# GpSimd's queue in the second node stage: the next chunk's x rows ahead of a finished chunk's scatter

## The edit

The code that brings in x rows becomes a function. It is called once ahead of the loop for chunk 0, and in turn c for chunk c+1 in place of chunk c; its wait becomes `added` = c for those rows. The scatters stand as they did.

```
+            def bring(c):
+                wait(gp, added, c - 1)
+                if c == C:
+                    ...
+                elif c % 2 == 0:
+                    gather(c)
+                else:
+                    gp.dma_start(xs[1][:, :, :], table[:, c // 2, :, :]).then_inc(x_loaded, 16)
+            bring(0)
             for c in range(C + 4):
-                if c <= C:
-                    wait(gp, added, c - 1)
-                    if c == C:
-                        ...
-                    elif c % 2 == 0:
-                        gather(c)
-                    else:
-                        gp.dma_start(xs[1][:, :, :], table[:, c // 2, :, :]).then_inc(x_loaded, 16)
+                if c < C:
+                    bring(c + 1)
                 if c >= 4:
                     scattered_chunk(gp, scattered, z_free, c - 4)
                 if 3 <= c < C + 3:
                     scatter_chunk(gp, B, "s_scatter", result, done, scattered, c - 3)
```

More of the change, by code:

```diff
@@ L2173, in gather @@
                       .then_inc(x_in[g], 16)
-            for c in range(C + 4):
-                if c <= C:
-                    wait(gp, added, c - 1)
-                    if c == C:
[L2178 to L2182, removed]
-                    elif c % 2 == 0:
-                        gather(c)
-                    else:
-                        gp.dma_start(xs[1][:, :, :], table[:, c // 2, :, :]).then_inc(x_loaded, 16)
+            def bring(c):
+                wait(gp, added, c - 1)
+                if c == C:
+                    for a in range(FIXED):
+                        wait(gp, x_in[a], 16 * (c // 2))
+                        gp.indirect_dma_start(out=xs[0][0:TH, a, :], out_offset=None, in_=B["x"],
+                                              in_offset=bass.IndirectOffsetOnAxis(ap=B["fix_x"][0:TH, a:a + 1], axis=0))\
+                          .then_inc(x_in[a], 16)
+                elif c % 2 == 0:
[3 more added lines that the diff above has]
+            bring(0)
+            for c in range(C + 4):
+                if c < C:
+                    bring(c + 1)
                 if c >= 4:
```

## The program it belongs to

```
row, col = (hyperedge_index[0], hyperedge_index[1])
out1 = prelu(hconv(x, W1, att1, b1, row, col), prelu_a)
out1 = hconv(out1, W2, att2, b2, row, col) + x
L0   = prelu(out1, prelu_a)
...
x = _layernorm(x + L0)                      # first norm
feat = concat([x[src], edge_attr])          # edge network
m    = gelu(feat @ W1 + b1) @ W2 + b2
agg  = segment_sum(m, dst)
h    = x + agg
x    = _layernorm(x + layernorm(h) * gamma + beta)
```

## The kernel as it stood

| | |
|---|---|
| median of 3 runs | 3764.25 us (3762.95 to 3766.64) |
| profiled execution: time, span | 3770.03 us, 3768.3 us |
| the stage, from its first x gather to its last result write | 2337.7 to 2855.7 us |
| busy in 2500 to 2600 us: PE, DVE, ACT, POOL | 75.68, 69.10, 70.82, 63.70 us |
| granted TensorE clock in 2500 to 2600 us | 0.74 |
| one x gather, one scatter by index (medians) | 972 ns, 992 ns |
| the plain load of an odd chunk, on POOL | 0.60 us |
| scatter, issue to landing (min, median, max) | 2.1, 2.3, 5.2 us |
| in 2400 to 2830 us: DVE L1555 waited for ACT L2090 | 114.7 us in 25 waits, longest 9.5 |
| in 2400 to 2830 us: ACT L2090 waited for PE L2069 | 95.7 us in 12 waits, longest 8.5 |
| start of the two additions L1555 after that of 2564.68 | 2578.38 and 2600.16 us, the latter after 8.89 us idle |

### Profiler output for the unedited kernel

One profiled execution on the slowest core, in us unless ns is written; L12 is line 12 of the kernel. 1 busy time (PEld: TensorE's weight loads), 2 busy tenths in 40 slices (PEclk: granted clock), 3 DMA queues, 4 the chain that ended last, 5 costly groups with the idle time before them and its releaser, 6 DMA issues. The chain is left out here.

```text
span 3768.3 us, 40353 instructions
## 1 busy us (share of the span) xinstructions
PE 1378.1 (37%) x4314; PEld 807.1 (21%) x4314; DVE 2845.9 (76%) x13000; ACT 1807.9 (48%) x7178; POOL 2343.7 (62%) x2412
## 2 busy tenths in 40 slices
PE   0011210003544635555500553777772441222231
PEld 0000100001223522222200221554451110222220
DVE  7875663645987968999978896766764888777875
ACT  0001223104872218888730784766764883354553
POOL 7756764766774537777710775456655772477776
PEclk9996555556777867777755775777775555555555
DMA  2213331024545634444303553344433441333332
GB/s 59 64 46 101 124 119 20 1 101 132 153 134 161 193 95 120 130 131 130 114 15 151 143 151 113 113 123 138 120 113 93 149 155 55 53 73 77 72 72 47
DMA packets 210231, 391.48 MB, mean 104 GB/s; under 512 B 52155, under 2 KB 133233, under 8 KB 208318
## 3 DMA queue, kind: packets, MB, share of 16 engines
q1 hardware_dynamic: 130270, 241.94, 19.0%
q0 software_dynamic: 77952, 140.46, 16.7%
q10 hardware_dynamic: 1888, 7.89, 0.6%
HBM read 216.57 MB, written 176.55 MB: 104 GB/s over the span
## 5 line engine op out<-in xcount | busy, mean ns | idle before, releaser
L1383 POOL DMA_INDIRECT big<-sums,s_dstart_i x392 | 376.5, 961 | 270.0 <-issue 138.3
L2208 POOL DMA_INDIRECT out_rows<-g_result,s_scatter x196 | 202.3, 1032 | 169.4 <-DVE g_result L1998 107.3
L2515 POOL DMA_INDIRECT v_y<-mixed,dst_start_i x196 | 188.5, 961 | 155.0 <-POOLq L970 89.7
L906 POOL DMA_INDIRECT gd_ring<-in_x,dst_gather x196 | 186.0, 949 | 99.1 <-issue 58.2
L2208 POOL DMA_INDIRECT out_rows<-v_result,d_scatter x196 | 196.9, 1005 | 77.0 <-issue 57.3
L1318 POOL DMA_INDIRECT back<-record,edge_of x196 | 191.6, 977 | 84.9 <-issue 54.9
L2250 POOL DMA_INDIRECT big<-mixed_m,src_start_i x196 | 188.7, 963 | 73.9 <-issue 59.4
L612 POOL DMA_INDIRECT big<-in_x,src_gather x196 | 190.8, 974 | 67.4 <-issue 61.2
L1072 POOL DMA_INDIRECT big<-hidden,src_start_i x196 | 188.0, 959 | 66.9 <-issue 57.3
L1075 POOL DMA_INDIRECT aj<-hidden_aj,dst_start_i x196 | 188.6, 962 | 59.8 <-issue 59.5
L1018 DVE TENSOR_TENSOR_SCAN big<-psum,big 128x99 f32<-128x99 f32 x780 | 198.9, 339 | 24.4 <-ACT big L992 24.3
(11 more groups left out here) (601 smaller groups left out, 6897.8 us busy)
## 6 DMA issues: line engine op xcount, KB each, us to landing
sums<-big SPq DMA_DIRECT2D x14, 1848.0 KB
zc_x<-in_x SPq DMA_DIRECT2D x38, 625.0 KB
out_rows<-zc_result SPq DMA_DIRECT2D x38, 625.0 KB
zn_x<-in_x SPq DMA_DIRECT2D x36, 625.0 KB
out_rows<-zn_result SPq DMA_DIRECT2D x36, 625.0 KB
hidden<-h_hid SPq DMA_DIRECT2D x28, 462.0 KB
x_dst<-gd_ring SPq DMA_DIRECT2D x28, 448.0 KB, 2.6
hr_keys<-sorted_keys SPq DMA_DIRECT2D x28, 448.0 KB
```

What stands on the lines that cost most here:

```text
L906: gp.indirect_dma_start(out=ring[:, t % RING, :], out_offset=None, in_=B["x"], in_offset=bass.IndirectOffsetOnAxis(ap=B["dst_gather"][:, t ...
L1383: gp.indirect_dma_start(out=big[:, t, :], out_offset=None, in_=B["sums"][layer], in_offset=bass.IndirectOffsetOnAxis(ap=B["s_dstart_i"][:, ...
L2208: gp.indirect_dma_start(out=B["out"], out_offset=bass.IndirectOffsetOnAxis(ap=B[name][:, t:t + 1], axis=0), in_=result[c % 2][:, g, :], in ...
L2515: gp.indirect_dma_start(out=ys[c % 2][:, g, :], out_offset=None, in_=B["mixed"], in_offset=bass.IndirectOffsetOnAxis(ap=B["dst_start_i"][: ...
```

## Expected

TensorE's product was taken to set the pair's length: 12 to 13 pairs at 3.9 to 4.5 us gain 48 to 56 us, taken as 50. Forecast 3714 us, range 3700 to 3745.

## On the chip

Faster: a run takes 1.5% less time than it did.

| | before | after |
|---|---|---|
| median | 3764.36 us | 3708.14 us (3706.64 to 3709.97) |
| ratio, 95% interval | | 0.985 (0.9833 to 0.9867) |
| span of the profiled execution | 3768.3 us | 3704.9 us |
| twelve steady pairs of turns | 426.15 us, 35.51 each | 366.46 us, 30.54 each |
| turn from an odd turn's addition to the next (the odd turn) | 13.70 us | 13.7 to 15.5 us, mostly 14.5 |

The pairs are read from the starts of the additions L1555 in the two timelines (2400.59 to 2826.74 and 2396.28 to 2762.74 us). 12 x 4.97 = 59.7 us are gained there, so the stage holds the whole gain; what the rest of the kernel adds or takes is of the size by which executions differ.

The account below looks back on a forecast made before the run.

Parts of the forecast that it names:

- The wait goes, 3.95 us per pair: In even turns, TensorE's wait for gathered x rows vanishes, so its product comes 3.95 us earlier per pair.
- The new wait for the result buffer costs nothing, or little: VectorE's next result write waits about 3 us for the later scatter's landing, inside its 8.9 us wait for TensorE's product.
- The odd turn keeps its length: The forecast took its 3.95 us per pair from the even turn's wait for x and named no odd-turn change.
- GpSimd's 28 us fit in the pair: GpSimd's 28 us of work per pair fit in the 31.5 us that remain of 35.5; the gather fills idle time.
- The way to the other side, release behind running gathers: Buffer release waits for seven queued gathers; odd turn grows by 5.3 us, even shrinks by 4: 3782 us; slower: 0.07.

## Review

### Why the prediction was right, and which terms were not

**The main cause.** The kernel fell from 3764.4 to 3708.1 us because the x rows of even chunks are gathered before TensorE needs them. Before, seven gathers stood behind seven scatters in GpSimd's queue, and TensorE waited for x in 13 even turns, 58.0 us in all; after, 4.4 us are left, at the first chunk. With the scatter ahead of the gather cut by three tiles in the old order the kernel took 3718.5 us; with the one behind the gather cut by as much, 3768.2 beside 3769.1. So it is the gather's start that counts, not the amount of GpSimd's work. With the gather alone moved it took 3718.4 us, with the plain load alone 3777.4, both beside 3766.7. The latter is slower because the last gather of a chunk then began just behind the start of an addition of VectorE and took 1.85 us in place of 0.95.

**The wait goes, 3.95 us per pair: right in kind, too small in size.** The forecast took from the even turn just the wait for x, so that TensorE's product would come 3.95 us earlier. VectorE had waited 8.9 us for that product; without the wait the even turn could fall from 21.8 to 13.7 us, the odd turn's length, by 8.1. The rest is the clock, a term that the forecast did not have. Behind the wait the granted clock was 0.50 (1.2 GHz), and start on x to the end of the product took 10.3 to 10.5 us; in the odd turns, at 1.00 (2.4 GHz), it took mostly 5.5. In the changed kernel's even turns it took 5.5 to 7.4 us, so 3 to 5 us per pair came back beside the wait. With TensorE kept busy during part of the wait, and nothing else changed, the kernel took 3751.2 beside 3766.7 us; that is about 1.3 us per pair, a lower bound, as in the turn looked at the clock was up for only the first 2 us of the work on x, and in one even turn of three not at all. The Trainium skill, "TensorE: Matmul & The Clock Gate", section "HAM oscillation — how this bites in real kernels", describes this pattern, a DMA wait in each turn of a loop after which TensorE starts at its lower clock; this trace agrees, with two x matmuls in 2.05 us behind the wait and in 1.02 us in the odd turns. That the pair read for the forecast had one of the shorter waits (3.95 us, 4.5 on average) matters little: the even turns took 21.8 us beside waits of 3.4 us and of 4.9.

**The new wait for the result buffer costs nothing, or little: wrong.** It was forecast as 3 us in the even turn, hidden in the 8.9 us that VectorE waited for the product. Measured are 2.4 us on average in the even turn and 1.1 in the odd one, 40.9 us in 23 waits of 2400 to 2780 us, and nearly all of it is on the path. With the wait for x and the low clock gone, each turn lasts about 13.7 us plus this wait: 13.7 + 2.3 = 16.0 beside 15.93 measured, 13.7 + 1.93 = 15.6 beside 15.47. The slack was counted at the old speed of the product, but shrank with it. With every scatter cut by three tiles in the new order the kernel took 3677.6 us, 31 less, and the odd turns came down to 13.7 us.

**The odd turn keeps its length: wrong, and the cause was not in the forecast.** It grew from 13.7 to 14.6 us on average. The buffer is released 0.15 us after the last scatter of a chunk has landed. The forecast had the scatter land 2.3 us behind its issue; ahead of the odd turns' write it landed after 4.4 to 5.5 us, ahead of the even ones' after 2.2 to 3.5. The late landings fall where SyncE had issued three transfers of 448 KB, two stores and a load, 1.1 to 2.2 us before: in two of them the DMA engines were busy for 0.84 and 0.97 of the time, in two of the quick ones for 0.34 and 0.37. With shorter scatters the late landings were in the even turns, and SyncE's transfers were just ahead of them there. So the traffic is the likely cause, but no run moved SyncE's transfers alone. Neither gathers nor a plain load behind the scatter explain it: the load stood behind the quick landings here and behind the late ones of the kernel with shorter scatters.

**The misses nearly cancel, which is luck.** Per pair 8.1 us could be gained; the even turn came down only to 15.9 us, 2.2 short of that, and the odd one grew by 0.9. That leaves the 4.97 us measured, 59.7 over the 12 steady pairs. The forecast had 3.95 gained and nothing lost. Its sum is loose besides: 12 to 13 pairs at 3.9 to 4.5 us are 47 to 58 us, not 48 to 56. The total, 56.2, fell beside the 50 that was taken.

**GpSimd's 28 us fit in the pair: right, but barely.** It was forecast that the gather fills time in which GpSimd was idle. In the steady turns there is no such time left: the gather begins right behind a scatter. The 21 indirect DMAs at 1.29 us and the load make about 28 us; one scatter of each pair begins 0.1 us behind VectorE's addition L2021 and takes 1.86 us in place of 0.98; and the queue stands still for 1.65 to 2.95 us, 2.1 on average, until the last scatter has landed, because the release of one result buffer is ahead of the next scatter in it. Together that is close to the 30.5 us of the pair. GpSimd's queue and the landings it waits for now set the stage.

**The way to the other side, release behind running gathers: absent.** The forecast feared that the release would wait until all seven gathers had run, 5.3 us, and argued against it that the sequencer runs ahead of them. It does: in one odd turn it was done at 2569.12 with a wait that stands behind all seven gathers, while the first of them ran from 2568.40 to 2569.39, and the release then waited for nothing but the landing. The Trainium skill, "Perfetto Trace Analysis", section "GPSIMD Engine Instruction", tells that the sequencer pushes an instruction on and is free for the next one before it executes; the trace agrees.

### What to carry to other kernels

In an in-order queue that feeds several consumers, find the transfer whose consumer waits, and see whether the engine was idle before the work ahead of it; moving it into that idle time adds nothing. Then recount the slack of every other wait at the new turn length, and not at the old: the next limit can be one that was hidden, here the release of a buffer and the queue's own wait for its landing. Where a release waits for a landing, look at what other queues send at that time. Move the small neighbours too: a load that was in time in the slow loop cost 10 us in the fast one.

### What the runs showed of the hardware

- GpSimd's sequencer ran at least six indirect DMAs ahead of the one that executed: in the changed kernel it was done with a wait behind seven gathers at 2569.12 us, when the first ran until 2569.39. A semaphore release behind the gathers came 0.15 us after the landing that it had to wait for, before the gathers had ended. With all scatters cut by three tiles it came even before the first gather ran, in ten odd turns of eleven; in the other it came at the end of the third gather, 5.4 us after the landing, and the trace doesn't tell why.
- A chunk's last scatter of 128 rows landed 2.2 to 3.5 us after its issue in the changed kernel's even turns, and after 4.4 to 5.5 us in the odd ones, where three 448 KB transfers of SyncE had been issued within 2.2 us before it. That the traffic is the cause was not tried apart. The Trainium skill, "DMA: Bandwidth & Descriptors", section "Anatomy of one DMA — SWDGE (gpsimd) path", puts about 2.0 us of fixed time on such a transfer; the trace agrees for the quick ones.
- An indirect DMA that GpSimd began 0.05 to 0.59 us after the start of VectorE's 128x896 f32 addition (1.09 us) took 1.35 to 1.89 us, in 126 of 126 cases; begun at most 0.01 us after that start, or at other times, none took over 1.15 us. A shift of 0.1 us so cost 0.9 us per pair.
- Two useless matmuls per even turn made the kernel 15 us faster, as TensorE then began on x at its upper clock in part of the turns: two x matmuls in 1.10 us in place of 2.05, at a granted clock of 0.92 in place of 0.50.
